# Moving the addition of the second bias to the residual from VectorE to GpSimd

## The chip, the cores and the metric

The kernel runs on one core of one Trainium2 chip. Its time is the device time of one execution in microseconds (us). Before the change the median of three runs is 188.56 us (187.5 to 188.77 us).

## The reference

The input `x` has the shape (4, 512, 256, 4): 4 batches, 512 rows, 256 columns and a depth of 4. Everything is fp32. A layer of three parts is computed:

```
h = einsum('bhid,oi,od->bho', x, weighted_sum, weight)     # (4, 512, 256)
n = layernorm(h)
# h = h + attention_block(n), where attention_block is:
q, k, v = split(rmsnorm(n, scale1) @ qkv_w.T)              # 16 heads of 16
q, k = exp(-q*q/2), exp(-k*k/2)
kv = k^T v;  z = 1 / (q . sum(k) + 1e-6);  a = q kv z
y = n + gamma * (a @ proj_w.T + proj_b)
m = gelu(rmsnorm(y, scale2) @ conv1_w.T + conv1_b) @ conv2_w.T + conv2_b
h = h + (y + gamma * m)
# h = h + ffn(layernorm(h)): DFT, product with a complex matrix, inverse DFT, real part, + bias
```

The "second bias" is `gamma * conv2_b`, one value for each of the 256 channels. It ends up in `h`, beside `y` and the product of conv2.

## The kernel before, in words

The kernel is written with one instruction stream for each engine and with semaphores between them. Nothing is reordered by a tool: the order in each engine's stream is the order of execution. SBUF tensors have 128 partitions. A batch of `h` is `h[:, b]`, 4 tiles of 128 rows by 256 channels, so 128 partitions by 1024 elements.

Each fp32 product is done as three TensorE products of parts: every operand is split into a high part (a rounded copy, made by ScalarE) and a low part (the operand less its high part, made by VectorE, in the functions whose names end in `lo_split`, and in `gelu_lo`). So TensorE waits on both engines at the start of each product.

The work goes through three stages.

- **Token stage** (start to about 60 us). `tok_mix` computes `h` of the 4 batches, ScalarE copies it to SBUF, VectorE takes its moments, GpSimd raises them to the power -1/2 (`r1_pow`), and ScalarE writes the normalised rows (`normalize1`, which counts up `xn_ready`, 4 for each batch).
- **QKV and attention stage** (about 60 to 117 us). For each batch TensorE computes q, k and v (`qkv`), the sums over rows (`kv`), turns the masked result (`kv_turn`, which waits for `kvm_ready` of VectorE's `kv_mask`), spreads the sum of k and applies the projection. VectorE also writes `u` from `h` (`layernorm1`, line 1127: h times its scale plus the first bias, 4 instructions per batch, counting up `u_ready`), and later adds the attention's product to `u` (`x1`). The last weight split, `c2_lo_split` (line 1091), stands in VectorE's stream between `layernorm1(0)` and `kv_mask(0)` (lines 1178 and 1180).
- **Conv stage** (about 117 us to the end). conv1, gelu, conv2, the second layer norm and the ffn of the batches overlap. VectorE's stream here is a list written out by hand (lines 1348 to 1422). For each batch it has `h_bias(b)` (line 1136: h += second bias), then `h_plus_x1(b)` (line 1234: h += u, after waiting for `hb_ready`), then `h1(b, p)`, which adds conv2's product.

`h_bias(b)` waits for three things: `bias_ready` at 2 (the bias vectors have been multiplied by gamma), `xn_ready` and `u_ready` at 4(b+1) (both readers of the plain `h` of this batch have finished).

GpSimd's stream is short: constants, a part of the token weights (`wtok_build`, line 999), `r1_pow` (line 966) and `biases` (line 961) in the token stage, two memsets of ones after `m_done` (line 1014), then `r2_pow(0..3)` (line 971), `r3_pow(0..2)` (line 984), and at the end the last bias of batches 2 and 3 (`late_ffn_bias`, line 979). `r2_pow(b)` waits for `ss2_ready`, the sums of squares by ScalarE; `normalize2(b)` of ScalarE waits for it. GpSimd issues no DMA. All DMAs are on SyncE's queue.

Of the kernel before, what the change touches and what calls it, by code (L numbers as in the profile page):

```python
# [33 lines left out]
ALU = mybir.AluOpType  # L34
# [3 lines left out]
B = 4  # L38
T = 512
TT = T // P  # L40
# [14 lines left out]
BC_GAMMA, BC_ATTN, BC_MLP, BC_FFN = range(4)  # L55
# [24 lines left out]
def build(nc, lead, x, vec, chan, qkv_w, proj_w, conv1_w, conv2_w, out):  # L80
    with ExitStack() as ctx:
        def sb(name, shape, dt=F32):
            return ctx.enter_context(nc.sbuf_tensor(name, shape, dt))

        def sem(name):
            return ctx.enter_context(nc.semaphore(name))
# [30 lines left out]
        h = sb("h", [P, B, TT, C])  # L117
# [72 lines left out]
        def over_tiles(vector):  # L190

            return chan_sb[:, vector:vector + 1, :].to_broadcast([P, TT, C])
# [10 lines left out]
        consts_ready, id_zeroed, mask_step, gains_ready, bias_ready, v_ones = (  # L203
            sem(n) for n in ("consts_ready", "id_zeroed", "mask_step", "gains_ready", "bias_ready", "v_ones"))
# [11 lines left out]
        bn1_ready, mv1_ready, st1_ready, r1_ready, nm1_ready, xn_ready, xt_done, xnhi_ready, xnlo_ready = (  # L216
            sem(n) for n in ("bn1_ready", "mv1_ready", "st1_ready", "r1_ready", "nm1_ready", "xn_ready", "xt_done",
                             "xnhi_ready", "xnlo_ready"))
# [7 lines left out]
        u_ready, hb_ready, x1_ready, s_ready = (sem(n) for n in ("u_ready", "hb_ready", "x1_ready", "s_ready"))  # L226
# [705 lines left out]
        def _(pool):  # L932
# [36 lines left out]
            def r2_pow(b):  # L969
                pool.wait_ge(ss2_ready, TT * (b + 1))  # L970
                nc.gpsimd.tensor_tensor(r2[:, b], ss2[:, b], minus_half[:, 0:TT], ALU.pow).then_inc(r2_ready, 1)  # L971

            def late_ffn_bias(b, p):
# [5 lines left out]
                nc.gpsimd.tensor_tensor(tiles, tiles, chan_sb[:, BC_FFN:BC_FFN + 1, :].to_broadcast([P, PAIR, C]),  # L979
                                        ALU.add).then_inc(late_hf_ready, 1)  # L980

            def r3_pow(b):
                pool.wait_ge(st3_ready, b + 1)
                nc.gpsimd.tensor_tensor(r3[:, b], st3[:], minus_half[:, 0:TT], ALU.pow).then_inc(r3_ready, 1)
# [27 lines left out]
            pool.wait_ge(m_done, 1)  # L1012
            for r in range(2):
                nc.gpsimd.memset(v[:, r, :, :, P:P + 1], 1.0).then_inc(v_ones, 1)
            for b in range(B):
                r2_pow(b)
            for b in range(B - 1):
                r3_pow(b)
            late_ffn_bias(2, 0)
            late_ffn_bias(2, 1)  # L1020
            late_ffn_bias(3, 0)
            r3_pow(B - 1)
            late_ffn_bias(3, 1)


        @block.vector
        def _(dve):
# [95 lines left out]
            def layernorm1(b):  # L1123

                dve.wait_ge(bias_ready, 1)
                for t in range(TT):
                    nc.vector.scalar_tensor_tensor(
                        out=u[:, b, t, :], in0=h[:, b, t, :], scalar=r1[:, b, 1, t:t + 1], in1=chan_sb[:, BC_ATTN],
                        op0=ALU.mult, op1=ALU.add).then_inc(u_ready, 1)

            def h_bias(b):

                dve.wait_ge(bias_ready, 2)
                dve.wait_ge(xn_ready, TT * (b + 1))
                dve.wait_ge(u_ready, TT * (b + 1))
                nc.vector.tensor_tensor(h[:, b], h[:, b], over_tiles(BC_MLP), ALU.add).then_inc(hb_ready, 1)

            def neg_freq():
                dve.wait_ge(freq_in, 16)
# [81 lines left out]
            def x1(b):  # L1221

                dve.wait_ge(u_ready, TT * (b + 1))
                for t in range(TT):
                    dve.wait_ge(attn_done, PAIRS * b + t // PAIR + 1)
                    nc.vector.scalar_tensor_tensor(
                        out=u[:, b, t, :], in0=ps[:, Z_BANKS[t // PAIR], (t % PAIR) * C:(t % PAIR + 1) * C],
                        scalar=nm1[:, b, 1, t:t + 1], in1=u[:, b, t, :], op0=ALU.add, op1=ALU.add).then_inc(x1_ready, 1)

            def h_plus_x1(b):  # L1230

                dve.wait_ge(x1_ready, TT * (b + 1))
                dve.wait_ge(hb_ready, b + 1)
                nc.vector.tensor_tensor(h[:, b], h[:, b], u[:, b], ALU.add).then_inc(s_ready, 1)
# [8 lines left out]
            def gelu_lo(b, j):  # L1243
                dve.wait_ge(gehi_ready, HT * b + j + 1)
                nc.vector.tensor_tensor(glo[:, b % 2, j, :], g[:, j, :], ghi[:, b % 2, j, :].bitcast(F32),  # L1245
                                        ALU.subtract).then_inc(gelo_ready, 1)
# [30 lines left out]
            def ffn_bias(b):  # L1277

                dve.wait_ge(nt_done, PAIRS * (b + 1))
                dve.wait_ge(bn3_ready, TT * (b + 1))  # L1280
                nc.vector.tensor_tensor(h[:, b], h[:, b], over_tiles(BC_FFN), ALU.add).then_inc(hf_ready, 1)
# [77 lines left out]
            gelu_lo(0, 2)  # L1359
            qz_lo_split(3)  # L1360
            gelu_lo(0, 3)
            h_bias(0)
            h_plus_x1(0)
            gelu_lo(1, 0)
            gelu_lo(1, 1)
            x1(3)
            h_bias(1)
            gelu_lo(1, 2)
            h1(0, 0)
            h_plus_x1(1)  # L1370
# [11 lines left out]
            xn2_lo_split(3)  # L1382
            ffn_bias(0)
            gelu_lo(2, 2)
            h_bias(2)
            h_plus_x1(2)
            gelu_lo(2, 3)
            result(0, 0)
# [8 lines left out]
            gelu_lo(3, 1)  # L1397
            h1(2, 0)
            ffn_bias(1)
            h_bias(3)  # L1400
            h_plus_x1(3)
            gelu_lo(3, 2)
            gelu_lo(3, 3)
# [67 lines left out]
```

## Time and profile before

| | before |
|---|---|
| median of 3 runs | 188.56 us (187.5 to 188.77) |
| the profiled execution | 188.69 us |
| its span (first to last instruction) | 187.0 us |
| TensorE matmul busy | 181.5 us, 97% |
| VectorE busy | 141.4 us, 76%, 278 instructions |
| ScalarE busy | 114.0 us, 61% |
| GpSimd busy | 32.8 us, 18%, 36 instructions |
| granted TensorE clock | 1.0 of full speed |

"Busy" is the time in which an engine had an instruction of its own in work. In the rows below PE is TensorE's matmul, PEld its weight load, DVE VectorE, ACT ScalarE, POOL GpSimd, SP SyncE. L1136 is line 1136 of the kernel. `out<-in` gives the tensors by name, and `128x1024` the partitions and elements of each. A row of a timeline begins with the start in us and the duration in us (from the first start to the last end where it merges several instructions, as `x4`); in brackets stands the idle time of the engine before it, and what ended it. Several names share memory: `chan_sb`, the channel vectors, lies in `x_ring`, and `q` and the staged conv2 weights lie in `wtok`; so `h<-h,x_ring` at line 1136 is the second bias.

### The profile page before, as it was taken

How to read it: one execution, taken by the hardware profiler on the slowest of the kernel's cores; microseconds unless marked ns; L12 is line 12 of the kernel's file. 1: busy time of each engine (PE TensorE's matmuls, PEld its weight loads, DVE VectorE, ACT ScalarE, POOL GpSimd, SP SyncE). 2: the span in 40 equal slices, each digit the busy share in tenths (PEclk: the TensorE clock that was granted, in tenths of full speed). 3: DMA queues.
4: the chain of work that ended last, by engine and by line, in shares of the span. 5: the costliest groups of instructions: out<-in, count | busy, mean ns of one | idle time of the engine just before them, and what ended most of it. 6: DMA issues, size and time to landing. Idle time of an engine off the chain costs nothing.

```text
span 187.0 us, 3490 instructions
## 1 busy us (share of the span) xinstructions
PE 181.5 (97%) x1346; PEld 171.1 (92%) x1346; DVE 141.4 (76%) x278; ACT 114.0 (61%) x224; POOL 32.8 (18%) x36
## 2 busy tenths in 40 slices
PE   7799999999999999999999999999999999999994
PEld 7699998999999898989988999888998999999993
DVE  0479765969698555983981996999884995898994
ACT  4096649967472895672387378999796633622220
POOL 3344050140611200000002000201130200020571
DMA  5986869737200000000000000000000001101106
GB/s 186 342 307 230 307 225 390 257 123 245 96 0 4 0 0 0 4 0 0 0 4 0 0 0 4 4 0 0 4 0 0 4 0 56 56 4 51 61 5 224
DMA packets 5200, 14.91 MB, mean 80 GB/s; under 512 B 704, under 2 KB 960, under 8 KB 5184
## 3 DMA queue, kind: packets, MB, share of 16 engines
q1 hardware_dynamic: 5184, 14.69, 22.1%
q8 instruction: 11, 0.18, 0.4%
q14 instruction: 5, 0.04, 0.1%
HBM read 12.59 MB, written 2.10 MB: 79 GB/s over the span
## 4 chain that ended last, share of the span: by engine, by line
PE 81%; DMA 6%; DVE 5%; ACT 2%; POOL 1%; SPq 1%; issue 1%
PE ps L290 18%; PE ps L291 18%; PE ps L292 18%; PE ps L348 7%; PE ps L433 4%; PE ps L429 4%; PE ps L431 4%; DMA x_ring<-lead 4%; PE ps L455 4%; DMA x_ring<-x 2%; DVE xlo_ring L1055 2%; PE ps L494 2%; POOL r L966 1%; SPq L250 1%; PE ps L405 1%; ACT xhi_ring L659 1%
## 5 line engine op out<-in xcount | busy, mean ns | idle before, releaser
L659 ACT ACTIVATE xhi_ring<-x_ring 128x512 fp32r<-128x512 f32 (+1 forms) x36 | 27.2, 770 | 6.0 <-DMA x_ring<-lead 3.6
L290 PE MATMUL ps<-wtok_hi,xhi_ring 128*128 128x256 f32 x96 | 26.9, 281 | 0.0
L292 PE MATMUL ps<-wtok_lo,xhi_ring 128*128 128x256 f32 x96 | 26.7, 278 | 0.0
L291 PE MATMUL ps<-wtok_hi,xlo_ring 128*128 128x256 f32 x96 | 26.7, 278 | 0.0
L659 ACT ACTIVATE xn_hi<-ps 128x512 fp32r<-128x512 f32 x24 | 13.1, 594 | 11.7 <-PE ps L348 11.7
L796 ACT ACTIVATE x_ring<-ps,vecs 128x512 f32<-128x512 f32 x16 | 11.0, 685 | 14.2 <-PE ps L292 14.0
L290 PEld LDWEIGHTS ps<-wtok_hi,xhi_ring 128*128 128x128 f32 x96 | 18.0, 188 | 0.0
L292 PEld LDWEIGHTS ps<-wtok_lo,xhi_ring 128*128 128x128 f32 x96 | 18.0, 188 | 0.0
L291 PEld LDWEIGHTS ps<-wtok_hi,xlo_ring 128*128 128x128 f32 x96 | 18.0, 188 | 0.0
L290 PE MATMUL ps<-c_hi,xhi_ring 128*128 128x256 f32 x64 | 18.0, 281 | 0.0
L291 PE MATMUL ps<-c_hi,xlo_ring 128*128 128x256 f32 x64 | 17.8, 278 | 0.0
L292 PE MATMUL ps<-c_lo,xhi_ring 128*128 128x256 f32 x64 | 17.7, 277 | 0.0
L971 POOL TENSOR_TENSOR r<-ss,minus_half 128x4 f32<-128x4 f32 x4 | 4.8, 1194 | 72.4 <-ACT xn L774 50.7
L1060 DVE TENSOR_TENSOR xlo_ring<-x_ring,xhi_ring 128x1024 fp32r<-128x1024 f32 x12 | 14.5, 1221 | 3.3 <-ACT xhi_ring L659 3.2
L1245 DVE TENSOR_TENSOR xlo_ring<-x_ring,xhi_ring 128x512 fp32r<-128x512 f32 x16 | 11.0, 688 | 7.2 <-ACT xhi_ring L659 7.1
L966 POOL TENSOR_TENSOR r<-st,minus_half 128x8 f32<-128x8 f32 x4 | 9.3, 2322 | 34.7 <-DVE st L1107 34.7
L728 ACT ACTIVATE k<-ps 128x256 f32<-128x256 f32 x16 | 6.1, 378 | 14.0 <-PE ps L433 13.8
L290 PE MATMUL ps<-xn_hi,c_hi 128*128 128x512 f32 x32 | 13.3, 417 | 0.2 <-DVE xn_lo L1239 0.2
L429 PE MATMUL ps<-qkv_hi,xn_hi 128*128 128x512 f32 x32 | 13.1, 408 | 0.0
L697 ACT ACTIVATE xn<-h,nm,r 128x256 f32<-128x256 f32 x16 | 8.3, 591 | 7.4 <-DVE nm L1112 7.4
L291 PE MATMUL ps<-xn_hi,c_lo 128*128 128x512 f32 x32 | 12.6, 394 | 0.0
L292 PE MATMUL ps<-xn_lo,c_hi 128*128 128x512 f32 x32 | 12.6, 394 | 0.0
(144 smaller groups left out, 543.9 us busy)
## 6 DMA issues: line engine op xcount, KB each, us to landing
x_ring<-x SPq DMA_DIRECT2D x12, 512.0 KB, 4.2
out<-h SPq DMA_DIRECT2D x7, 256.0 KB, 2.0
x_ring<-lead SPq DMA_DIRECT2D x3, 512.0 KB, 7.5
wtok<-conv_w SPq DMA_DIRECT2D x2, 512.0 KB, 4.4
wtok<-qkv_w SPq DMA_DIRECT2D x1, 768.0 KB, 5.4
x_ring<-lead SPq DMA_DIRECT2D x2, 256.0 KB, 4.5
k<-lead SPq DMA_DIRECT2D x1, 512.0 KB, 5.4
x_ring<-chan SPq DMA_DIRECT2D x1, 512.0 KB, 3.7
```

The costliest lines, as they stand in the source:

```text
L290: nc.tensor.matmul(bank_ap, w_hi, m_hi_, start=first, stop=False)
L291: nc.tensor.matmul(bank_ap, w_lo, m_hi_, start=False, stop=False)
L292: return nc.tensor.matmul(bank_ap, w_hi, m_lo_, start=False, stop=last)
L348: mm = nc.tensor.transpose(ps[:, bank, (c * PAIR + t) * P:(c * PAIR + t + 1) * P], tiles[:, PAIR * p + t, c * P:(c + 1) * P], ident[:])
L429: nc.tensor.matmul(ps[:, bank, :], xn_hi[:, b, c, rows], qkv_hi[:, c, C:3 * C], start=(c == 0), stop=False)
L431: nc.tensor.matmul(ps[:, bank, :], xn_hi[:, b, c, rows], qkv_lo[:, c, C:3 * C], start=False, stop=False)
L659: nc.scalar.activation(dst, src, ACT.Copy).then_inc(done, 1)
L697: nc.scalar.activation(xn[:, t, :], h[:, b, t, :], ACT.Identity, bias=nm1[:, b, 0, t:t + 1], scale=r1[:, b, 0, t:t + 1]).then_inc(xn_ready, 1)
L796: nc.scalar.activation(g[:, j, :], ps[:, CONV1_BANKS[(HT * b + j) % 2], :], ACT.Gelu, bias=vecs[:, V_CONV1B + j:V_CONV1B + j + 1]).then_in ...
L966: nc.gpsimd.tensor_tensor(r1[:, b].rearrange("p n t -> p (n t)"), st1[:].rearrange("p n t -> p (n t)"), minus_half[:], ALU.pow).then_inc(r ...
L1060: nc.vector.tensor_tensor(xlo_ring[:, d, :], x_ring[:, d, :], xhi_ring[:, d, :].bitcast(F32), ALU.subtract).then_inc(xlo_ready, 1)
L1245: nc.vector.tensor_tensor(glo[:, b % 2, j, :], g[:, j, :], ghi[:, b % 2, j, :].bitcast(F32), ALU.subtract).then_inc(gelo_ready, 1)
```

## The change

`h_bias` moves from VectorE's stream to GpSimd's, with the same three waits and the same single instruction of 128x1024. On GpSimd the calls for batches 0 and 1 stand behind the two memsets of ones, then `r2_pow(0)`, then the calls for batches 2 and 3, then `r2_pow(1)` to `r2_pow(3)`. The four calls in VectorE's conv stage are taken out; nothing is put in their place.

```diff
@@ gpsimd
+            def h_bias(b):
+
+                pool.wait_ge(bias_ready, 2)
+                pool.wait_ge(xn_ready, TT * (b + 1))
+                pool.wait_ge(u_ready, TT * (b + 1))
+                nc.gpsimd.tensor_tensor(h[:, b], h[:, b], over_tiles(BC_MLP), ALU.add).then_inc(hb_ready, 1)
+
@@
                 nc.gpsimd.memset(v[:, r, :, :, P:P + 1], 1.0).then_inc(v_ones, 1)
-            for b in range(B):
+            h_bias(0)
+            h_bias(1)
+            r2_pow(0)
+            h_bias(2)
+            h_bias(3)
+            for b in range(1, B):
                 r2_pow(b)
@@ vector
-            def h_bias(b):
-
-                dve.wait_ge(bias_ready, 2)
-                dve.wait_ge(xn_ready, TT * (b + 1))
-                dve.wait_ge(u_ready, TT * (b + 1))
-                nc.vector.tensor_tensor(h[:, b], h[:, b], over_tiles(BC_MLP), ALU.add).then_inc(hb_ready, 1)
@@
             gelu_lo(0, 3)
-            h_bias(0)
             h_plus_x1(0)
@@
             x1(3)
-            h_bias(1)
             gelu_lo(1, 2)
@@
             gelu_lo(2, 2)
-            h_bias(2)
             h_plus_x1(2)
@@
             ffn_bias(1)
-            h_bias(3)
             h_plus_x1(3)
```

## Rows read from the trace of the kernel before

**Rows 1.** The page, parts 1 (busy us, share) and 4 (the chain by engine).
```profile
PE 181.5 (97%) x1346; PEld 171.1 (92%) x1346; DVE 141.4 (76%) x278; ACT 114.0 (61%) x224; POOL 32.8 (18%) x36
...
PE 81%; DMA 6%; DVE 5%; ACT 2%; POOL 1%; SPq 1%; issue 1%
```

**Rows 2.** Busy us by stretch: PE, PEld, DVE, ACT, POOL, clock, DMA share, GB/s.
```profile
127.00:140.00 13.00, 13.00 (x96) 12.16 (x95) 11.12 (x16) 11.31 (x32) 2.77 (x2) 1.00 0.00 1
140.00:150.00 10.00, 9.81 (x68) 8.81 (x67) 7.12 (x19) 6.53 (x13) 1.38 (x1) 1.00 0.01 2
```

**Rows 3.** Timeline of TensorE, the one instruction with idle time before it after 100 us.
```profile
140.88 0.50 PE L290 MATMUL ps<-xn_hi,c_hi 128*128 128x512 f32 x1 [0.19 <-DVE xn_lo L1239]
```

**Rows 4.** Groups by line and shape: busy us, mean ns | idle before.
```profile
L1136 DVE TENSOR_TENSOR h<-h,x_ring 128x1024 f32<-128x1024 f32 x4 | 4.9, 1218 | 0.0
...
L979 POOL TENSOR_TENSOR h<-h,x_ring 128x512 f32<-128x512 f32 x4 | 5.1, 1291 | 0.0
...
L961 POOL TENSOR_TENSOR x_ring<-x_ring 128x256 f32<-128x256 f32 x2 | 1.4, 732 | 0.0
```

**Rows 5.** Timeline of GpSimd, 61 to 118 us.
```profile
61.66 0.15 POOL L1014 MEMSET v<- 128x8 f32 x2
99.92 1.01 POOL L971 TENSOR_TENSOR r<-ss,minus_half 128x4 f32<-128x4 f32 x1 [38.10 <-ACT xn L774]
116.79 1.01 POOL L971 TENSOR_TENSOR r<-ss,minus_half 128x4 f32<-128x4 f32 x1 [15.87 <-ACT x_ring L774]
```

**Rows 6.** Timeline of VectorE, 69 to 75 us: batch 0.
```profile
69.48 1.67 DVE L1127 SCALAR_TENSOR_TENSOR u<-h,r,x_ring 128x256 f32<-128x256 f32 x4
71.62 1.23 DVE L1091 TENSOR_TENSOR c_lo<-wtok,c_hi 128x1024 fp32r<-128x1024 f32 x1 [0.48 <-ACT c_hi L659]
73.50 0.42 DVE L1178 TENSOR_TENSOR kv_masked<-ps,headmask 128x256 f32<-128x256 f32 x1 [0.65 <-PE ps L455]
73.84 0.15 DVE L1180 COPY ksum<-ps 128x2 f32<-128x2 f32 x1
```

**Rows 7.** Timeline of VectorE and GpSimd, 8 to 16 us: both at work.
```profile
8.98 2.50 POOL L999 TENSOR_TENSOR wtok<-u,v 128x512 f32<-128x512 f32 x2 [2.11 <-DMA v<-lead]
...
10.27 1.77 DVE L1055 TENSOR_TENSOR xlo_ring<-x_ring,xhi_ring 128x512 fp32r<-128x512 f32 x1 [2.35 <-ACT xhi_ring L659]
12.07 0.69 DVE L1049 TENSOR_TENSOR wtok_lo<-wtok,wtok_hi 128x512 fp32r<-128x512 f32 x1
```

**Rows 8.** Timeline of TensorE's weight loads, and VectorE's copy ahead of the second.
```profile
74.46 0.37 PEld L464 LDWEIGHTS ps<-ident,kv_masked 128*128 128x128 f32 x2
...
114.17 0.25 PEld L464 LDWEIGHTS ps<-ident,kv_masked 128*128 128x128 f32 x2
...
113.95 0.15 DVE L1180 COPY ksum<-ps 128x2 f32<-128x2 f32 x1
```

**Rows 9.** Timeline of VectorE, 80 to 113 us: the other batches.
```profile
80.51 1.67 DVE L1127 SCALAR_TENSOR_TENSOR u<-h,r,x_ring 128x256 f32<-128x256 f32 x4
82.62 1.29 DVE L1211 TENSOR_TENSOR wtok_lo<-ps,wtok_hi 128x512 fp32r<-128x512 f32 x2 [0.45 <-ACT wtok_hi L659]
...
94.41 1.66 DVE L1127 SCALAR_TENSOR_TENSOR u<-h,r,x_ring 128x256 f32<-128x256 f32 x4
...
101.10 0.42 DVE L1178 TENSOR_TENSOR kv_masked<-ps,headmask 128x256 f32<-128x256 f32 x1 [3.83 <-PE ps L455]
...
109.67 1.67 DVE L1127 SCALAR_TENSOR_TENSOR u<-h,r,x_ring 128x256 f32<-128x256 f32 x4
111.25 1.29 DVE L1211 TENSOR_TENSOR wtok_lo<-ps,wtok_hi 128x512 fp32r<-128x512 f32 x2
```

**Rows 10.** Timeline of GpSimd and VectorE, 175 to 180 us: both at work.
```profile
175.87 3.79 POOL L979 TENSOR_TENSOR h<-h,x_ring 128x512 f32<-128x512 f32 x3
...
177.86 0.69 DVE L1252 TENSOR_TENSOR h<-h,ps 128x512 f32<-128x512 f32 x1
```

**Rows 11.** Timeline of TensorE's weight loads at 102 us.
```profile
102.06 0.37 PEld L464 LDWEIGHTS ps<-ident,kv_masked 128*128 128x128 f32 x2
```

## The prediction, on record before the result was known

> **What bounds the kernel now.** I read the page's busy shares and chain first. TensorE is busy for 181.5 us of a span of 187.0 us and holds 81% of the chain that ended last; VectorE holds 5% [rows 1]. So a microsecond counts only if it is one in which TensorE stands still.
>
> Second, the busy time by stretch in the conv stage, where the four additions are taken out. From 127 to 140 us TensorE is busy for all 13.00 us, VectorE for 11.12 us; from 140 to 150 us TensorE is busy for 9.81 us of 10 [rows 2]. The missing 0.19 us is one wait [rows 3], the only idle time of TensorE that its timeline shows between 100 us and the tail. It is put down to VectorE's low part, but that instruction had itself waited for ScalarE's high part. Beyond it there is no TensorE time in this stage that a less busy VectorE could give back.
>
> Third, the timelines of GpSimd and VectorE in the stage that the additions move to, 62 to 117 us, to see what runs beside them.
>
> **What is removed.** Four VectorE additions of 128x1024, 1.218 us each, 4.9 us in all [rows 4]. They are covered by TensorE, so I value them at 0 on the path. The bounds: no less than 0, since nothing is put in their place; at most the 0.19 us of [rows 3], and as much again in the tail, where VectorE ends behind GpSimd's and TensorE's work and where the additions are long over. I take 0: the wait of [rows 3] ends with ScalarE's copy of a product that TensorE itself had just made.
>
> **What is added: GpSimd's time.** The shape 128x1024 has no row on GpSimd. The two nearest are 1.291 us for 512 elements and 0.732 us for 256 [rows 4], so 0.559 us for each further 256. From 512 to 1024 that adds 1.12 us: **2.41 us** for one addition. The upper bound is twice 1.291 us, 2.58 us. Four take about 9.6 us on an engine that does nothing from 61.8 to 99.92 us and from 100.93 to 116.79 us [rows 5], so its own time is covered. What waits behind each on GpSimd's stream:
> - Batch 0 can start when the fourth `layernorm1(0)` instruction has ended, at 69.48 + 1.67 = 71.15 us [rows 6], batch 1 at 80.51 + 1.67 = 82.18 us [rows 9]. Both are over by 85 us, and `r2_pow(0)` behind them starts at 99.92 us: not delayed.
> - Batch 2 would be ready at 94.41 + 1.66 = 96.07 us [rows 9] but stands behind `r2_pow(0)`, so it starts at 99.92 + 1.01 = 100.93 us and ends at about 103.3 us. The only reader of its result, `h_plus_x1(2)`, stands far down in VectorE's conv stage.
> - Batch 3 starts at 109.67 + 1.67 = 111.34 us [rows 9] and ends at about 113.8 us. `r2_pow(1)` starts at 116.79 us [rows 5]: 3 us to spare. No later `r2_pow` has an addition in front of it.
>
> GpSimd issues no DMA, so no transfer is moved.
>
> **What is added: VectorE held up.** Here is the one cost. At 10.27 us VectorE began a subtraction of two SBUF tensors, 128x512, while GpSimd was in the second of two products. It took 1.77 us and ended at 12.04 us; GpSimd had ended at 8.98 + 2.50 = 11.48 us. The same shape takes 0.69 us in the next instruction [rows 7]. It ended 0.56 us behind GpSimd, so it had stood until GpSimd had finished, and only 0.13 us of its 0.69 us had been done beside it. Where VectorE has one operand in PSUM, nothing of this is seen: during three GpSimd additions from 175.87 to 179.66 us a 128x512 addition with a PSUM operand takes 0.69 us [rows 10]. So I look for VectorE instructions with two SBUF operands beside the four additions:
> - Batch 1, 82.2 to 84.7 us: VectorE does two subtractions with a PSUM operand [rows 9]. Free.
> - Batch 2, 101.0 to 103.3 us: the mask product reads PSUM [rows 9], and copies follow it. Free.
> - Batch 3, 111.4 to 113.8 us: again subtractions with a PSUM operand [rows 9]. Free.
> - Batch 0: GpSimd starts at about 71.2 us, VectorE's `c2_lo_split` only at 71.62 us, since it waits for ScalarE [rows 6]. It reads two SBUF tensors. GpSimd is 0.4 us ahead and holds it up.
>
> The working for batch 0: GpSimd ends at 71.23 + 2.41 = 73.64 us. The subtraction ends 1.23 - 0.13 = 1.10 us later, at 74.74 us, in place of 72.85 us. Nobody waits long for that result, but `kv_mask(0)` stands behind it on VectorE. Its first instruction started at 73.50 us. One instruction starts some 0.08 us before the one ahead ends (73.84 against 73.92 us [rows 6]), so it now starts at 74.66 us, and its second ends 0.49 us later, as before (73.99 - 73.50), at 75.15 us. TensorE's load follows 0.07 us behind that copy where they are closest (114.10 to 114.17 us [rows 8]): 75.22 us. Before, the load was at 74.46 us [rows 8]. **TensorE stands still for 0.76 us**, and as it has no idle time to make that up from, the end moves by as much. With 2.58 us for the addition it is 0.93 us.
>
> What the rows leave open is whether an addition twice as long holds VectorE throughout. If it let go after 1.29 us, as long as the longest add seen, `c2_lo_split` would end at 71.23 + 1.29 + 1.10 = 73.62 us, the mask at most 0.04 us late, and TensorE would not wait at all: the lower bound, 0. I take the whole length, since in [rows 7] VectorE stood until GpSimd's instruction ended.
>
> The Trainium skill bears on this point (SBUF — State Buffer, "SBUF: two separate sides"): the port pair that the two engines share goes to whoever starts first, for the whole instruction, against a VectorE instruction with two SBUF inputs. By that rule the sum would be +0.76 us, where the lower bound above would be 0. On the length seen here, 512 elements, the trace agrees (1.77 us for 0.69 us); that it holds for 1024 elements no row here shows.
>
> **The sum.** The profiled execution took 188.69 us, 187.0 us of it span; 188.69 + 0.76 = 189.45 us. The median shown is 0.13 us below the profiled execution, so I forecast **189.3 us**, 0.4% above 188.56.
>
> **The rivals.**
> - *No stall* (0.22): GpSimd's longer addition lets VectorE in, or `c2_lo_split` gets there first, for which GpSimd would have to start 0.4 us later than its wait allows. Time 188.6 us. For it: the 0.4 us of slack in front of `kv_turn(0)` (73.99 + 0.07 = 74.06 against 74.46 us) absorbs any delay smaller than that. Against: [rows 7].
> - *Faster* (0.08): the freed 4.9 us of VectorE reach TensorE. Its price is bounded by 0.19 us in the conv stage [rows 3] and as much in the tail: 188.2 us. To be over 1% faster, TensorE would need 1.9 us of waiting on VectorE, and the stretches show none of that size.
> - *Slower than before* (0.06): GpSimd's addition holds up everything that VectorE does, PSUM operand or not. Batch 0 costs 0.76 us as above. In batch 1 the two subtractions of 82.62 us would end at about 85.8 us, just as the mask starts: 0. In batch 2 the mask of 101.10 us would stand until 103.3 us, its copy end at 103.7 us, and the load of 102.06 us [rows 11] come at 103.8 us: 1.7 us. In batch 3 the second subtraction would end at 114.4 us, the copy at 114.8 us, the load at 114.9 in place of 114.17 us: 0.7 us. Together 3.2 us, 191.7 us. It decides from the first mask product that is stretched at 101 us. Against it: [rows 10].
> - *The change doesn't do what it says*: "as soon as the layer norm is there" fails for batch 2, which waits 4.9 us behind `r2_pow(0)`; that costs nothing, and is in the sum.
>
> **How the numbers follow.** The forecast, a stall of 0.5 to 0.95 us, has 0.62, the rivals 0.22, 0.08 and 0.06, and 0.02 is left for what I don't see. A measurement of this kernel can tell about 1% (1.9 us) from no change. All cases but the third rival lie within it: same 0.90. Slower by over 1%: 0.07, the third rival and a little. Faster by over 1%: 0.03. The runs shown spread over 1.3 us, more than the cases differ. So the range goes from 187.5 us (no change, and a median as low as the lowest run shown) to 190.4 us (188.56 + 0.93, and 0.9 us of spread); it leaves out the third rival.
>
> **What would show it.** Right: line 1136's addition on GpSimd at about 71.2 us with about 2.4 us; line 1091 at 71.6 us stretched from 1.23 to about 3.1 us; a wait of TensorE of about 0.76 us at the load of line 464 at 75.2 us, put down to VectorE; all later matmuls later by that much; lines 1211 and 1178 beside the other three additions with their old durations. Wrong: line 1091 unstretched or let go early; a mask product stretched at 101 us; or a start of the last stage that is earlier than before. The forecast falls too if an addition of 1024 elements takes 3 us or more, or if the order of GpSimd and VectorE at 71.2 us turns around.

## The result, and the profile after

The changed kernel took 190.8 us (median of 4 runs, 189.95 to 191.57 us) against 188.62 us for the kernel before: a ratio of **1.012, 95% interval 1.0083 to 1.0158**, about 2.2 us slower. The forecast was 189.3 us, slower by 0.4%, with a range that ended at 190.4 us. Run again, the same program gave 1.0096 (1.0065 to 1.0127).

The profiled execution took 189.95 us. First the page's opening lines (its part 1; [rows 1] are those of before):

```profile
span 187.9 us, 3490 instructions
PE 182.8 (97%) x1346; PEld 172.1 (92%) x1346; DVE 139.0 (74%) x274; ACT 113.9 (61%) x224; POOL 42.2 (22%) x40
```

GpSimd is busy for 9.4 us more, VectorE for 2.4 us less, not 4.9: something on VectorE has grown, by up to 2.5 us. The timeline of VectorE from 69 to 76 us, against [rows 6]:

```profile
71.48 3.13 DVE L1103 TENSOR_TENSOR c_lo<-wtok,c_hi 128x1024 fp32r<-128x1024 f32 x1 [0.48 <-ACT c_hi L659]
74.54 0.41 DVE L1183 TENSOR_TENSOR kv_masked<-ps,headmask 128x256 f32<-128x256 f32 x1
74.87 0.14 DVE L1185 COPY ksum<-ps 128x2 f32<-128x2 f32 x1
```

`c_lo_split` (now line 1103) takes 3.13 us in place of 1.23 us (1.9 us of the 2.5), and the mask product has no idle time in front of it any more: it waits for its own engine. GpSimd's side, by shape and as a timeline from 71 to 114 us:

```profile
L987 POOL TENSOR_TENSOR h<-h,x_ring 128x1024 f32<-128x1024 f32 x4 | 9.5, 2385 | 27.1 <-DVE u L1139 27.1
```
```profile
71.17 2.36 POOL L987 TENSOR_TENSOR h<-h,x_ring 128x1024 f32<-128x1024 f32 x1 [9.61 <-DVE u L1139]
82.78 2.40 POOL L987 TENSOR_TENSOR h<-h,x_ring 128x1024 f32<-128x1024 f32 x1 [9.26 <-DVE u L1139]
100.35 1.02 POOL L971 TENSOR_TENSOR r<-ss,minus_half 128x4 f32<-128x4 f32 x1 [15.17 <-ACT xn L774]
101.34 2.41 POOL L987 TENSOR_TENSOR h<-h,x_ring 128x1024 f32<-128x1024 f32 x1
111.95 2.37 POOL L987 TENSOR_TENSOR h<-h,x_ring 128x1024 f32<-128x1024 f32 x1 [8.19 <-DVE u L1139]
```

The addition started at 71.17 us, 0.31 us ahead of `c_lo_split`, and ended at 73.53 us; `c_lo_split` ended at 74.61 us, 1.08 us behind it (1.10 us was forecast). Beside the other three additions VectorE's instructions kept their durations (timeline of VectorE, against [rows 9]):

```profile
83.05 1.29 DVE L1216 TENSOR_TENSOR wtok_lo<-ps,wtok_hi 128x512 fp32r<-128x512 f32 x2 [0.44 <-ACT wtok_hi L659]
...
101.53 0.42 DVE L1183 TENSOR_TENSOR kv_masked<-ps,headmask 128x256 f32<-128x256 f32 x1 [3.83 <-PE ps L455]
...
111.69 1.28 DVE L1216 TENSOR_TENSOR wtok_lo<-ps,wtok_hi 128x512 fp32r<-128x512 f32 x2
```

TensorE's new wait, first in its timeline, then in that of its weight loads:

```profile
75.07 0.44 PE L464 MATMUL ps<-ident,kv_masked 128*128 128x128 f32 x2 [0.36 <-DVE ksum L1185]
```
```profile
75.07 0.20 PEld L464 LDWEIGHTS ps<-ident,kv_masked 128*128 128x128 f32 x2 [0.79 <-DVE ksum L1185]
```

The conv stage, by stretch (columns as in [rows 2]). VectorE has 2.4 us less to do from 127 to 140 us, and TensorE misses the same 0.2 us as before:

```profile
127.00:140.00 13.00, 13.00 (x94) 12.07 (x93) 8.76 (x15) 11.21 (x32) 2.65 (x2) 1.00 0.01 1
140.00:150.00 10.00, 9.80 (x68) 8.85 (x68) 7.11 (x18) 6.84 (x13) 1.23 (x1) 1.00 0.01 2
```

So the forecast mechanism is there, in its place. Its price can be read at the matmuls behind it, against those before it. The trace of the changed kernel is 0.14 us ahead until the stall, and 0.44 us behind after it (TensorE's timeline, the product of line 429 on either side, first before, then after):

```profile
73.22 0.48 PE L429 MATMUL ps<-qkv_hi,xn_hi 128*128 128x512 f32 x1
75.04 0.48 PE L429 MATMUL ps<-qkv_hi,xn_hi 128*128 128x512 f32 x1
```
```profile
73.08 0.48 PE L429 MATMUL ps<-qkv_hi,xn_hi 128*128 128x512 f32 x1
75.48 0.48 PE L429 MATMUL ps<-qkv_hi,xn_hi 128*128 128x512 f32 x1
```

That is 0.58 us, and it does not make 2.2 us. To see where the rest is I take three lengths out of every trace and run:

- **the body**: from the start of GpSimd's fourth `r1_pow` (about 60 us) to the end of VectorE's last instruction. Before: 60.08 to 184.81, 124.73 us. After: 59.83 to 185.25, 125.42 us, 0.69 us more. 0.58 us of it is the stall; the other 0.1 us is no more than the body of the kernel before differs between two traces (e12_before_again, 124.84 us).
- **the tail**: from there to the end of the span, in which the last two output DMAs land. Before 2.19 us, after 2.65 us.
- **outside**: a run's time less its span. In the 137 runs of the kernel before that stand beside the experiments or among them 1.67 to 1.86 us (all but three of them below 1.8), in all 10 runs of the changed one 2.04 to 2.13 us.

Everything before 60 us belongs to the loads and swings by itself: the fourth `r1_pow` starts between 59.0 and 61.3 us over all traces.

### The profile page after: what moved, and what is told of

Its sections match the earlier page's. It is cut to its first block, busy times and chain, and to the rows that moved or that the text cites. A ratio compares the mean times of both kernels' runs of the same rounds, so it can differ in the third digit from the quotient of the medians.

```text
span 187.9 us, 3490 instructions
## 1 busy us (share of the span) xinstructions
PE 182.8 (97%) x1346; PEld 172.1 (92%) x1346; DVE 139.0 (74%) x274; ACT 113.9 (61%) x224; POOL 42.2 (22%) x40
## 4 chain that ended last, share of the span: by engine, by line
PE 90%; DMA 3%; issue 2%; ACT 2%; DVE 1%; SPq 1%
PE ps L290 20%; PE ps L292 20%; PE ps L291 20%; PE ps L348 7%; PE ps L429 3%; PE ps L433 3%; PE ps L431 3%; PE ps L455 3%; DMA k<-lead 3%; PE ps L393 2%; PE ps L494 2%; PE ps L321 2%; PE ps L317 2%; PE ps L310 2%; PE ps L405 1%
## 5 line engine op out<-in xcount | busy, mean ns | idle before, releaser
L987 POOL TENSOR_TENSOR h<-h,x_ring 128x1024 f32<-128x1024 f32 x4 | 9.5, 2385 | 27.1 <-DVE u L1139 27.1
```

Source lines behind the costliest of these rows:

```text
L987: nc.gpsimd.tensor_tensor(h[:, b], h[:, b], over_tiles(BC_MLP), ALU.add).then_inc(hb_ready, 1)
```

## The experiments

Theory A is the prediction's: one stall. Theory B is that there is a second cost. The diffs are against the changed kernel unless they say otherwise. The kernels of a group ran on one chip, beside their own runs of the kernel before; the changed program's second sample shows how far two comparisons of it stand apart (1.012, 1.0096). Ratios can be compared closely only within a group.

### Group 1: undoing parts

**e1_after_again**: the changed kernel, unaltered.

> The changed kernel once more, unaltered. Theory A (one stall: GpSimd's addition for batch 0 holds up c2_lo_split, and TensorE stands still behind it; the trace shows its work 0.58 us later from there on): the ratio to the kernel before comes out near 1.003 to 1.005, and what the first comparison showed above that (1.012) was spread of the DMAs at the start and at the end. Theory B (there is a second cost that the first trace does not show, of some 1.5 us, in some or all executions): again 1.010 to 1.014. In the profile both expect line 1103 at about 3.1 us and a wait of 0.4 us of TensorE for line 1185.

Measured: 1.0096 (1.0065 to 1.0127). The trace has a body of 125.42 us again and a tail of 2.59 us; outside 2.04 to 2.13 us. The interval lies above theory A's 1.003 to 1.005: theory A alone falls.

**e2_wait_c2**

```diff
+            pool.wait_ge(c2lo_ready, 1)
             h_bias(0)
             h_bias(1)
             r2_pow(0)
```

> The changed kernel with one wait more on GpSimd: its addition for batch 0 starts only when c2_lo_split has ended (c2lo_ready). Theory A: line 1103 (c2_lo_split, a line or so lower) is back at 1.23 us, TensorE has no wait at line 464, and the time is that of the kernel before, ratio 0.999 to 1.001. Theory B (the cost lies with GpSimd's work elsewhere or with the program as a whole): the stall is gone from the trace, yet the ratio stays above 1.007.

Measured: 1.0038 (1.0008 to 1.0068). VectorE and GpSimd in the trace of e2_wait_c2:

```profile
71.94 1.22 DVE L1104 TENSOR_TENSOR c_lo<-wtok,c_hi 128x1024 fp32r<-128x1024 f32 x1 [0.48 <-ACT c_hi L659]
```
```profile
73.24 2.39 POOL L987 TENSOR_TENSOR h<-h,x_ring 128x1024 f32<-128x1024 f32 x1 [11.20 <-DVE c_lo L1104]
```

The stretch is gone, and so is TensorE's wait; the body is 124.82 us. 0.6% came back, more than the 0.3% of the stall (the intervals allow it), and 0.4% stayed, between what the two theories had expected. The tail is 3.08 us, outside it takes 1.96 to 2.02 us.

**e3_batch0_only**

```diff
@@ gpsimd
             h_bias(0)
-            h_bias(1)
             r2_pow(0)
-            h_bias(2)
-            h_bias(3)
@@ vector: h_bias_dve is the old VectorE function
             x1(3)
+            h_bias_dve(1)
             gelu_lo(1, 2)
@@ and in the same way ahead of h_plus_x1(2) and h_plus_x1(3)
```

> Only the addition for batch 0 is done by GpSimd; those for batches 1 to 3 stay on VectorE where they were. Theory A: the same stall and the same time as the whole change, ratio 1.003 to 1.005 if the first comparison was spread, and equal to e1_after_again within 0.2%. Theory B: below e1_after_again by what batches 1 to 3 cost, 0.5% or more.

Measured: 1.0036 (1.0008 to 1.0063), the stall and nothing else: `c_lo_split` 3.14 us, body 125.32 us, tail 2.18 us, outside 1.68 to 1.77 us. It is not equal to the whole change. The size of theory A's stall is right here, and batches 1 to 3 cost something that is not a stall.

**e4_batches123**

```diff
@@ gpsimd
-            h_bias(0)
             h_bias(1)
             r2_pow(0)
             h_bias(2)
             h_bias(3)
@@ vector, with a semaphore of its own
+            h_bias_dve(0)
             h_plus_x1(0)
```

> The addition for batch 0 stays on VectorE in the conv stage; GpSimd does those for batches 1 to 3. Theory A: no stretched VectorE instruction and no new wait of TensorE, ratio 0.999 to 1.001. Theory B: the three additions cost what the trace does not show, ratio 1.005 or more.

Measured: 1.0016 (0.9995 to 1.0037), between the two. No stretch, no wait of TensorE at line 464, body 125.04 us (0.2 to 0.3 us more than without the change; why, no run shows), and a tail of 2.63 us. Outside 1.67 to 1.75 us.

The traces point away from what the engines do: tail and time outside changed in kernels whose work in the tail is the same. What differed was the length of the streams.

### Group 2: the streams' lengths

**e5_waits_only** (against the kernel before)

```diff
@@ gpsimd; h_waits(b) has the three waits of h_bias(b), and no addition
+            h_waits(0)
+            h_waits(1)
+            r2_pow(0)
+            h_waits(2)
+            h_waits(3)
-            for b in range(B):
+            for b in range(1, B):
                 r2_pow(b)
```

> The kernel before, with nothing moved: GpSimd only passes through the twelve waits that the change puts into its stream, at the same places, and does no addition. The theory of the stall alone: ratio 1.000, and about 1.7 us outside the span, as in the kernel before. The rival that came up with the first four kernels (the changed program and the one with its c2lo_ready wait took 2.0 to 2.1 us outside their span in every execution, the kernel before and the two partial moves 1.7 us): a longer stream of GpSimd, whatever it does, costs about 0.4 us outside the span and up to 1 us in it; then 2.0 us or more outside and a ratio of 1.002 to 1.008.

Measured: 1.0013 (0.9992 to 1.0033), tail 2.21 us, outside 1.66 to 1.76 us. Twelve waits on GpSimd alone do nothing that can be measured.

**e6_few_waits**

```diff
             def h_bias(b):
-                pool.wait_ge(bias_ready, 2)
-                pool.wait_ge(xn_ready, TT * (b + 1))
+                if b == 0:
+                    pool.wait_ge(bias_ready, 2)
+                    pool.wait_ge(xn_ready, TT * B)
                 pool.wait_ge(u_ready, TT * (b + 1))
```

> All four additions on GpSimd at the same places, the stall left in, but with six of the twelve waits taken out because an earlier one covers them (bias_ready and xn_ready are waited for once, at their final counts). Theory of the stream's length: about 1.7 us outside the span, and the ratio falls from 1.010 to 1.003 to 1.005, which is the stall. Theory that the additions themselves cost the rest: ratio 1.008 or more, as for the whole change.

Measured: 1.0066 (1.0041 to 1.0091). The time outside is back at 1.70 to 1.77 us, as its theory said; the ratio is not at 1.003 to 1.005, because the tail is 3.14 us.

**e7_few_waits_c2**: e6_few_waits with the wait of e2_wait_c2.

> The same with one wait more: the addition for batch 0 starts when c2_lo_split has ended. No stall and a short stream: both theories together give ratio 0.999 to 1.002. If the additions cost something else, it stays at 1.004 as with the long stream.

Measured: 1.0038 (1.0018 to 1.0058). No stall (body 124.72 us), outside 1.67 to 1.76 us, tail 2.73 us. The miss is the tail.

**e8_no_bias** (against the kernel before). This kernel leaves the second bias out of `h` altogether, so its output lacks it; it is there for its time.

```diff
@@ vector: the four calls of h_bias are taken out
             def h_plus_x1(b):
 
                 dve.wait_ge(x1_ready, TT * (b + 1))
-                dve.wait_ge(hb_ready, b + 1)
+                dve.wait_ge(xn_ready, TT * (b + 1))
+                dve.wait_ge(u_ready, TT * (b + 1))
```

> The second bias is left out altogether: no addition on either engine (h_plus_x1 waits for the two readers of h instead). It prices the 4.9 us of VectorE that the change frees, with GpSimd's stream as before. If they are covered, as predicted, the ratio is 0.998 to 1.001 (at most 0.2 us of TensorE's wait to gain). If the freed time were worth something that the added costs hide, it is 0.996 or less.

Measured: **1.0032 (1.0011 to 1.0053)**: a kernel that does four additions less, and has only waits exchanged besides, is slower. Body 124.74 us, tail 2.60 us, outside 1.67 to 1.77 us. GpSimd's stream is untouched here, so the tail goes with VectorE's. The ratio is what neither expectation had.

### Group 3: filling VectorE's stream up

**e9_pad_dve**

```diff
@@ vector: h_waits(b) has the three waits of the old h_bias(b), and no addition
+            h_waits(0)
             h_plus_x1(0)
@@
+            h_waits(1)
             gelu_lo(1, 2)
@@ and in the same way ahead of h_plus_x1(2) and h_plus_x1(3)
```

> The whole change, with the twelve waits of the four taken-out additions left in VectorE's stream at their old places (they have long been met there). Theory 1, from the first eight kernels: each part of the time above the stall comes with a changed layout of the program's streams (2.6 us and more from VectorE's last instruction to the end of the span wherever three or four additions have left VectorE's stream, 2.2 us elsewhere; 2.0 us outside the span where also GpSimd's stream has grown by twelve waits or more). With VectorE's stream nearly as long as before, the tail is 2.2 us again, the time outside 1.7 us, and the ratio 1.003 to 1.005: the stall alone. Theory 2 (it is the work that GpSimd does, or its own longer stream): as the whole change, 1.009 to 1.012.

Measured: 1.0042 (1.0018 to 1.0065), the stall (`c_lo_split` 3.14 us, body 125.32 us) with a tail of 2.24 us. The time outside did not come back: 2.05 to 2.13 us. So the tail belongs to VectorE's stream, the time outside to GpSimd's.

**e10_pad_dve_c2**: the same, with the wait of e2_wait_c2.

> The same, and GpSimd's addition for batch 0 waits for the end of c2_lo_split. Theory 1: no stall, tail 2.2 us, 1.7 us outside, ratio 0.999 to 1.002. Theory 2: 1.004 or more, as with the short stream.

Measured: 1.0023 (1.0001 to 1.0045): body 124.82 us, tail 2.17 us, outside 1.95 to 2.05 us. The 0.3 us outside are what is left.

**e11_no_bias_pad**: e8_no_bias (it leaves out the bias too) with the waits of e9_pad_dve.

> The second bias left out altogether, as before in e8_no_bias (1.003, although it does less), with the twelve waits left in VectorE's stream. Theory 1: tail 2.2 us and ratio 0.998 to 1.001. Theory 2 (less VectorE work in the conv stage itself makes the end later): 1.003 again.

Measured: 0.9995 (0.9969 to 1.0021), tail 2.21 us. The 4.9 us of VectorE are worth nothing that can be measured, and the waits alone take e8_no_bias's 0.3% away (the two ran in different groups; their tails, 2.60 and 2.21 us, say the same).

**e12_before_again**: the kernel before, unaltered.

> The kernel before, unaltered, once more beside its own runs. It shows what a comparison can tell: every theory expects 1.000 within 0.002. Its trace is a second sample: theory 1 expects 2.2 us from VectorE's last instruction to the end of the span and 124.7 us from GpSimd's fourth r1_pow to VectorE's last instruction; if the tail is instead a matter of the single execution, it can come out at 2.6 us or more.

Measured: 1.0005 (0.9984 to 1.0026), body 124.84 us, tail 2.18 us.

**What stands in the tail.** The instruction streams are fetched by DMAs of their own, the queues q8 and q14 of the page's part 3. In half a microsecond (181.5 to 182.0 us) the kernel before has its last fetch on q14, and then no more:

```profile
q8 instruction: 1, 0.02, 14.1%
q14 instruction: 1, 0.01, 5.2%
```

In the changed kernel q14 has nothing there. Its last packet falls between 184.8 and 185.3 us, among the writes of the last outputs:

```profile
q1 hardware_dynamic: 32, 0.05, 24.5%
q14 instruction: 1, 0.01, 3.9%
```

The last two outputs (128 KB each) are issued the same way in both, the first 0.50 us before VectorE's end (184.31 and 184.75 us), the second just behind it; they land in 1.8 us in the kernel before and 2.2 us in the changed one (DMA issues: KB each, median us to landing):

```profile
out<-h SPq DMA_DIRECT2D x2, 128.0 KB, 1.8
```
```profile
out<-h SPq DMA_DIRECT2D x2, 128.0 KB, 2.2
```

The packets of the outputs show what is late. From 1.46 us behind VectorE's end on, the kernel before has none left, and e9_pad_dve has none either. The changed kernel still has eight, in 0.39 us, and e6_few_waits twenty-two, in 1.00 us (packets, MB, share of the 16 DMA engines, first the changed kernel from 186.71 to 187.10 us, then e6_few_waits from 186.42 to 187.42 us):

```profile
q1 hardware_dynamic: 8, 0.01, 5.3%
```
```profile
q1 hardware_dynamic: 22, 0.02, 6.3%
```

One engine of 16 at work all the time would be 6.25%. So the bulk of the output is through at the same time in all of them, and a remainder of one engine's worth comes late. Which engine a packet ran on the trace does not say.

Across the traces, the start of the last packet of q14 within the span, and the tail:

| kernels | last q14 packet, us before VectorE's end | tail, us |
|---|---|---|
| before, e12, e3, e5, e11, e13, e16 | 3.1 to 3.2 | 2.12 to 2.21 |
| e9, e10, e15 | 1.5 | 2.17 to 2.24 |
| e4 | 0.9 | 2.63 |
| e2 | 0.7 | 3.08 |
| after, e1, e7, e8 | 0.1 to 0.2 | 2.59 to 2.73 |
| e6, e14 | 0.2 | 3.14, 3.18 |

Without exception a packet 1.5 us or more ahead goes with a tail of 2.1 to 2.2 us, and one within the last microsecond with 2.6 to 3.2 us. It moves with VectorE's stream (e8 to e11), and not with twelve waits in GpSimd's (e5); small changes move it too (e16 has one wait more in VectorE's stream than e9, and e2 differs from the changed kernel by one wait of GpSimd's). How late the remainder comes, its place does not tell: in the changed kernel and in e14 the packet starts 0.2 us ahead, and the tails are 0.5 us apart. That the packet itself holds up the output's packets is what the table suggests and is not shown; no kernel here moved the packet without changing a stream.

The Trainium skill bears on this (Runtime: NRT & Kernel Launch, "Instruction fetch mechanics"): each engine's sequencer fetches its instructions in blocks by a DMA queue of its own while it executes, at a cost that is mostly hidden. The trace agrees that fetches run as DMAs on queues of their own while the program executes (11 packets on q8, 5 on q14). What a fetch costs by itself no run here shows; where the last one lies beside the last output, the tail is 0.4 to 1.0 us longer.

### Group 4: what was still open

**e13_more_waits**: e5_waits_only with each pair of calls made twice.

```diff
             h_waits(0)
             h_waits(1)
+            h_waits(0)
+            h_waits(1)
             r2_pow(0)
             h_waits(2)
             h_waits(3)
+            h_waits(2)
+            h_waits(3)
```

> The kernel before with nothing moved; GpSimd passes through twenty-four waits more (twelve were in e5_waits_only, which took 1.72 us outside the span and a ratio of 1.001). Theory 1 (the time outside the span goes by the length of GpSimd's stream): 2.0 to 2.1 us outside and a ratio of about 1.002. Theory 2 (it needs the moved additions): 1.7 us outside and 1.000 to 1.001.

Measured: 1.0009 (0.9986 to 1.0033). Outside, 2.04 to 2.11 us in six of ten runs and 1.69 to 1.75 us in the other four. So a longer stream of GpSimd by itself can bring the 2.0 to 2.1 us, here not in every run, while twelve waits (e5_waits_only) did not.

**e14_pad_at_end**

```diff
             result(3, 1)
+            for b in range(B):
+                h_waits(b)
```

> The whole change, with the twelve waits that e9_pad_dve put at the old places of the additions put behind VectorE's last instruction instead. Theory 1 (the place of the last instructions in VectorE's stream matters): the tail stays at 2.6 us or more and the ratio near 1.010. Theory 2 (the whole length matters): tail about 2.2 us, ratio 1.004 to 1.006 as for e9_pad_dve.

Measured: 1.0067 (1.0039 to 1.0094), tail 3.18 us, outside 2.07 to 2.14 us. Behind the last instruction the same twelve waits do not help the tail: it is the place of the instructions in VectorE's stream that counts. The ratio lies between the two that were expected, near the second.

**e15_all_three**: e6_few_waits, with the wait of e2_wait_c2 and the waits of e9_pad_dve.

> All four additions on GpSimd, with the three costs taken away together: the addition for batch 0 waits for the end of c2_lo_split, six of GpSimd's waits are merged, and VectorE's stream is filled up with the twelve waits. If the three parts are the whole of it: no wait of TensorE at line 464, tail 2.2 us, 1.7 us outside, ratio 0.999 to 1.002. If something else costs time, 1.003 or more.

Measured: **1.0004 (0.9986 to 1.0022)**. Body 124.76 us, tail 2.17 us, outside 1.67 to 1.75 us. All four additions are on GpSimd, and the time is that of the kernel before. TensorE's waits in its trace (us in total, times, longest us):

```profile
PE ps L562 <- POOL minus_half L936: 1.1, 1, 1.1
PE ps L290 <- DVE xn_lo L1251: 0.2, 1, 0.2
```

**e16_halves** (against e9_pad_dve)

```diff
@@ h_bias(0), on GpSimd
+                    for p in range(PAIRS):
+                        tiles = h[:, 0, PAIR * p:PAIR * (p + 1), :]
+                        op = nc.gpsimd.tensor_tensor(
+                            tiles, tiles, chan_sb[:, BC_MLP:BC_MLP + 1, :].to_broadcast([P, PAIR, C]), ALU.add)
+                        op.then_inc(hb_ready if p else hb_half, 1)
@@ h_plus_x1(b), on VectorE
+                dve.wait_ge(hb_half, 1)
```

> As e9_pad_dve (1.004), with the addition for batch 0 done as two of 128x512. If GpSimd keeps VectorE out for one instruction and no longer, c2_lo_split starts when the first half ends, at about 1.3 us behind GpSimd's start, lasts about 2.0 us by the trace instead of 3.1 us, the second half is held up in its turn to some 2.1 us, and TensorE has no wait at line 464: ratio 1.002 (the time outside the span stays). If two additions back to back keep VectorE out as one does, the 3.1 us and the wait of 0.4 us stay.

Measured: 1.0001 (0.9980 to 1.0021). Its timelines of VectorE and GpSimd:

```profile
71.47 2.06 DVE L1110 TENSOR_TENSOR c_lo<-wtok,c_hi 128x1024 fp32r<-128x1024 f32 x1 [0.48 <-ACT c_hi L659]
73.45 0.41 DVE L1195 TENSOR_TENSOR kv_masked<-ps,headmask 128x256 f32<-128x256 f32 x1
```
```profile
71.17 3.52 POOL L992 TENSOR_TENSOR h<-h,x_ring 128x512 f32<-128x512 f32 x2 [9.50 <-DVE u L1146]
```

`c_lo_split` got in after the first half (1.28 us long, over at 72.45 us) and ended 1.08 us later, at 73.53 us. The two halves took 3.52 us in place of 2.58: the second took 2.28 us beside VectorE's subtraction. TensorE has no wait at line 464, the body is 124.73 us, and the time outside is 1.97 to 2.04 us. The stall is a matter of the instruction's length.

## Why the prediction was wrong

**Right, as the prediction put it:**

- *What bounds the kernel*, and the additions' worth as work: 0 was taken, and e11_no_bias_pad gives 0.9995.
- *GpSimd's time*: 2.41 us forecast for one addition, 2.385 us measured. The order on GpSimd's stream held; no `r2_pow` was delayed by an addition.
- *VectorE held up*, and only for batch 0: 3.13 us where "about 3.1 us" stood, the other three free. The two sides of the open point came out by the longer one, and e16_halves shows that the short one is what two halves do. On this the trace agrees with the rule of the Trainium skill (SBUF — State Buffer, "SBUF: two separate sides") for 1024 elements too.
- *The third rival*, VectorE held up as a whole, is refuted by the rows at 83, 101 and 111 us. *No stall* is refuted for one instruction of 1024 elements, and *Faster* by e8_no_bias and e11_no_bias_pad.

**A term mis-sized**: the 0.76 us of TensorE. The load was indeed later by that much (75.07 us against 74.46 us, in a trace that was 0.14 us ahead). But before the change the load started 0.23 us ahead of its matmul (74.46 against 74.69 us), and in the changed kernel both start at 75.07 us. The matmul lost 0.52 us at that place, and everything behind it 0.58 us. The price is read at the matmul, not at its load.

**The step that failed** is "What is removed", in its bound: "no less than 0, since nothing is put in their place". Taking instructions out of VectorE's stream was not free: without them the tail is 0.4 us longer in both traces of the changed program and in e8_no_bias, and waits in their places take that away. What moved there is the last packet of q14, from 3.2 us ahead of VectorE's end to 0.2 us, beside the last output; that it is the cause is argued from the table, not shown. The same kind of omission is in "GpSimd's time": its stream was checked for what waits behind each addition, and not for growing, which took 0.4 us outside the span, the part that the sum had carried over unchanged. With these the sum is 0.58 + 0.4 + 0.4 = 1.4 us, 190.0 us: still within the range. The measured 190.8 us is another 0.8 us above, and that stays open.

Some of it may be chance, for three reasons. The second sample, 1.0096 with an interval from 1.0065, allows the 1.4 us (1.0074); the first, from 1.0083, does not. If the changes of body, tail and time outside are added up for each of the seventeen comparisons (from its trace and its runs, against the kernel before), the sum lies inside the measured interval in fifteen: the first sample came out above its sum (1.012, sum 1.0075), and e14_pad_at_end below (1.0067, sum 1.0107), although it has the changed kernel's streams up to VectorE's last instruction. And the stretch before 60 us, which the three terms leave out, swings by 2 us between the traces. Whether the moved streams also cost something there, no run shows.

The range was too narrow for a reason of the same kind: it had no term for a cost that no engine's row carries.

## What to carry to other kernels

- Before an elementwise operation is moved to GpSimd, look for VectorE instructions with two SBUF operands beside it, and for who waits behind them. Here the three additions beside PSUM operands stretched nothing, and the one beside two SBUF operands cost 0.58 us. Not every GpSimd instruction does this: in the kernel before, a subtraction of two SBUF tensors at 130.56 us took its usual 0.69 us inside `r2_pow` (four elements per partition, 130.39 to 131.51 us), which had itself started while VectorE's addition `h_plus_x1` was in work. A wait for the VectorE instruction that it would hold up, or two halves in place of one long instruction, took the stall away.
- At differences of a few tenths of a per cent, compare the body, the tail and the time outside the span apart. A kernel that does less can be slower; where an instruction fetch lies beside the last output's DMA, a few waits that are already met, put where the instructions were, show whether the stream's length is behind it. They took the tail back to 2.2 us in e9_pad_dve, e10_pad_dve_c2, e11_no_bias_pad and e15_all_three; put at the end of the stream (e14_pad_at_end), they did not.

## What the runs showed of the hardware that I had not expected

- Leaving out four VectorE instructions of 1.22 us made the kernel 0.3% slower (e8_no_bias, 1.0032), and with twelve waits that were already met the loss was gone (e11_no_bias_pad, 0.9995).
- The place of the last packet of q14, one of 0.01 MB, goes with the difference between a tail of 2.1 to 2.2 us and one of 2.6 to 3.2 us in all 18 traces. What comes late is 5.3% to 6.3% of the DMA engines' time, about one engine of 16.
- The time outside the span is about 1.7 us or 1.95 to 2.14 us, by the length of GpSimd's stream: 1.7 us with up to three additions and nine waits more, with four and six or seven, or with twelve waits alone; the longer time with four or five additions and twelve waits or thirteen, and in six of ten runs with twenty-four waits alone. Why, no run shows.
- The hold goes both ways: GpSimd's second half took 2.28 us in place of 1.28 us while VectorE's 1024 elements went through (e16_halves). The kernel before has it too: its `r1_pow` took 2.56 us where a subtraction of two SBUF tensors, 1.22 us long, had started 0.17 us ahead (25.48 and 25.31 us), and 1.64 us at 60.08 us with VectorE idle.
